# Who asks for the last groups' rows, in what order, and when the dense products begin

### What is the reference?

```python
h = _layernorm(x) * (1 + ca) + sa
x = x + ga * attention(h)          # q, k rms-normed, softmax, sigmoid gate, @ Wo + bo
h = _layernorm(x) * (1 + cb) + sb
rw = softmax(h @ router_w.T)       # 32 experts
vals, idx = top_k(rw, 2)
w_masked = zeros_like(rw).at[arange(T)[:, None], idx].set(vals)
for w_e, W_e in zip(w_masked.T, expert_weights):
    acc = acc + h * w_e[:, None] @ W_e
x = x + gb * acc
```

### Which lines change?

SyncE asks for all four units of the last nine groups, where ScalarE asked for two of each; `load_half`, `load_behind` and `shared` are gone. SyncE's order is four groups, one combination's loads, and then two groups behind each turn's loads, where it was nine groups and then all loads of combinations. GpSimd no longer waits for a product (`ye_ps`) after each gather. `QTURN` is 1 instead of 2: the quarters take turns 1 to 8 and not 2 to 9, on both engines.

```diff
-QTURN = 2
+QTURN = 1
...
-def shared(g):
-
-    return g >= BEHIND[0][1]
...
                 wait(sp, xsT_ps, g - (XB - 1))
-                n = UG // 2 if shared(g) else UG
-                rows = unit_values(mybir.EngineType.SP, chunk, local * UG, n, ROWS_E - UR)
-                for k in range(n):
+                rows = unit_values(mybir.EngineType.SP, chunk, local * UG, UG, ROWS_E - UR)
+                for k in range(UG):
                     sp.dma_start(xs_sb[:, g % XB, k, :], xs_d[chunk.set][bass.ds(rows[k], UR), :]).then_inc(xt_ld[g % XB], 16)
...
-            for group in BEHIND:
+            for group in BEHIND[:XB]:
                 load_group(*group)
             unsaved = [*combined_in(STEPS - 2), *combined_in(STEPS - 1)]
             for i in range(-1, TURNS + FB):
                 turn(i, unsaved)
+                for group in BEHIND[XB + 2 * (i + 1):XB + 2 * (i + 2)]:
+                    load_group(*group)
...
-            done = BEHIND[0][1]
             for n in range(COMBINED, NS):
                 gather(n, range(TOPK * TB))
-                if done + 2 < LAST.base + LAST.groups:
-                    done += 2
-                    gp.wait_ge(ye_ps, done)
...
-            def load_half(chunk, g, local):
-
-                if local == 0:
-                    for i in range(2):
-                        act.wait_ge(scat[i], 16 * TOPK * TB * ((chunk.hi + 1 - i) // 2))
-                    act.wait_ge(lead_st[chunk.set], 16 * lead_stores[chunk.set])
-                    act.wait_ge(table_d, chunk.c + 1)
-                wait(act, xsT_ps, g - (XB - 1))
-                rows = unit_values(mybir.EngineType.Activation, chunk, local * UG + UG // 2, UG // 2, ROWS_E - UR)
-                for k in range(UG // 2):
-                    act.dma_start(xs_sb[:, g % XB, UG // 2 + k, :],
-                                  xs_d[chunk.set][bass.ds(rows[k], UR), :]).then_inc(xt_ld[g % XB], 16)
-
-            def load_behind(i):
-
-                if i + XB < len(BEHIND):
-                    load_half(*BEHIND[i + XB])
...
-                if s == STEPS - 1:
-                    for chunk, g, local in BEHIND[0:XB]:
-                        load_half(chunk, g, local)
...
             rows_in(BEHIND[0][1])
-            load_behind(0)
             for i, (chunk, g, local) in enumerate(BEHIND):
                 if i + 1 < len(BEHIND):
                     rows_in(g + 1)
-                    load_behind(i + 1)
                 rows_back(g)
                 store_group(chunk, g, local)
```

### Where does the old version spend its time?

The page is one execution under the profiler, slowest core; times in us unless marked ns, Lnnn a source line. Parts: engine busy times, 40 slices in busy tenths (PEclk is TensorE's granted clock), DMA queues, the critical chain, the costliest instruction groups (busy, mean ns, idle before and its releaser), DMA issues. The chain is left out here.

```text
span 826.0 us, 23386 instructions
## 1 busy us (share of the span) xinstructions
PE 706.5 (86%) x6334; PEld 488.8 (59%) x6334; DVE 686.1 (83%) x2015; ACT 563.7 (68%) x1300; POOL 507.2 (61%) x846
## 2 busy tenths in 40 slices
PE   4448999999999889999999999888889998765787
PEld 1125566556656556676666666666556665654687
DVE  4658899999999978899999988999999975553687
ACT  2218788887888768888888888777778776462300
POOL 5212346666666656666665677777767776775774
PEclk9559999999999999999999999999999999787999
DMA  2374555656655576777766767777767765798842
GB/s 78 85 202 117 125 151 150 156 148 159 161 150 139 144 178 172 185 190 188 192 187 176 201 195 202 189 191 186 187 176 191 188 163 169 213 270 239 263 117 87
DMA packets 178000, 141.69 MB, mean 172 GB/s; under 512 B 19540, under 2 KB 162612, under 8 KB 177876
## 3 DMA queue, kind: packets, MB, share of 16 engines
q1 hardware_dynamic: 120212, 98.36, 46.3%
q10 hardware_dynamic: 49984, 26.10, 10.8%
q0 software_dynamic: 7680, 15.74, 6.8%
HBM read 81.77 MB, written 57.80 MB: 169 GB/s over the span
## 5 line engine op out<-in xcount | busy, mean ns | idle before, releaser
L1427 DVE TENSOR_REDUCE negmax<-mx_ps 128x2 f32<-128x512 f32 x512 | 341.0, 679 | 46.3 <-PE mx_ps L1967 43.0
L1096 ACT ACTIVATE pr<-st_ps 128x512 f32<-128x512 f32 x512 | 285.1, 602 | 47.4 <-PE st_ps L2002 42.4
L1967 PE MATMUL mx_ps<-k_aug,q_aug 126*128 126x256 bf16 x1024 | 194.0, 278 | 50.9 <-DVE negmax L1427 24.2
L2002 PE MATMUL st_ps<-q_aug,k_aug 128*128 128x256 bf16 x1024 | 177.4, 273 | 0.8 <-DMA q_aug<-mrows 0.4
L1967 PEld LDWEIGHTS mx_ps<-k_aug,q_aug 126*128 126x128 bf16 x1024 | 85.2, 100 | 125.4 <-issue 117.4
L909 POOL DMA_INDIRECT xs_d<-h,slot x120 | 120.4, 1004 | 44.9 <-issue 34.8
L2016 PE MATMUL o_ps<-pr,v_aug 128*32 128x256 f32 x2048 | 137.4, 385 | 7.6 <-ACT pr L1096 5.5
L924 POOL DMA_INDIRECT yg<-ys_d,gidx x120 | 117.1, 975 | 40.2 <-issue 30.9
L2002 PEld LDWEIGHTS st_ps<-q_aug,k_aug 128*128 128x128 bf16 x1024 | 95.7, 97 | 28.7 <-issue 11.7
L2016 PEld LDWEIGHTS o_ps<-pr,v_aug 128*32 128x32 f32 x2048 | 56.3, 109 | 56.0 <-issue 35.8
L784 POOL TENSOR_TENSOR qn<-qkvg,rstd 128x256 f32<-128x256 f32 x64 | 39.2, 638 | 58.9 <-DVE rstd L1343 58.4
(11 more groups left out here) (192 smaller groups left out, 1286.2 us busy)
## 6 DMA issues: line engine op xcount, KB each, us to landing
ys_d<-ys_sb ACTq DMA_DIRECT2D x62, 256.0 KB, 3.6
xs_sb<-xs_d SPq DMA_DIRECT2D x230, 64.0 KB
q_aug<-q_d SPq DMA_DIRECT2D x64, 192.0 KB
mod_o<-mod_d SPq DMA_DIRECT2D x32, 256.0 KB
bias_p<-bias_d SPq DMA_DIRECT2D x32, 200.0 KB, 4.3
q_d<-parts SPq DMA_DIRECT2D x32, 192.0 KB
k_d<-parts SPq DMA_DIRECT2D x32, 192.0 KB
k_aug<-k_d SPq DMA_DIRECT2D x64, 96.0 KB
```

The lines of the kernel that those rows point to most:

```text
L1096: nc.scalar.activation(pr[:, h % PR], st_ps[score_bank(b, h)][:], ACT.Exp, scale=SCALE).then_inc(exp_d, 1)
L1427: v.tensor_reduce(negmax[:, :, h], mx_ps[h % 2][:], AX.X, ALU.max, negate=True).then_inc(mx_d, 1)
L1967: last = t_.matmul(mx_ps[h % 2][:, qc], q_aug[b.par][0:MROW, h, qc * P:(qc + 1) * P], k_aug[b.par][0:MROW, h, :], start=True, stop=True)
L2002: last = t_.matmul(st_ps[score_bank(b, h)][:, kc], k_aug[b.par][:, h, kc * P:(kc + 1) * P], q_aug[b.par][:, h, :], start=True, stop=True)
```

### How long did it take before?

| | |
|---|---|
| median of 3 runs | 826.25 us |
| the profiled execution | 827.71 us, span 826.0 us |
| TensorE, matmuls busy | 706.5 us (86%) |
| VectorE busy | 686.1 us (83%) |
| ScalarE busy | 563.7 us (68%) |
| GpSimd busy | 507.2 us (61%) |
| 745 to 826 us: VectorE waited for a combination's loads | 16.6 us in 2 waits, the longest 12.2 |
| 745 to 826 us: TensorE waited for rows of a group | 6.3 us in 2 waits, the longest 6.1 |
| 745 to 826 us: GpSimd waited for a group's product | 5.5 us, once |
| 745 to 760 us and 760 to 775 us: DMA share | 0.86 and 0.92 |

### What was predicted before the run?

One ordered stream sets the end: TensorE's last nine groups, then quarters alternating with VectorE's multiplications, then leftover combinations. Quarters 0.8 us sooner and one more combination, +1.83 us, give about +1 us: 827.3 us, between 822.5 and 831.5.

### Did it help?

The edit hardly moved the run time (+0.3%).

| | before | after |
|---|---|---|
| median | 827.11 us (34 runs, 823.08 to 830.09) | 828.62 us (34 runs, 825.31 to 834.33) |
| ratio to before | | 1.003, 95% interval 1.0018 to 1.0043 |
| span of the profiled execution | 826.0 us | 830.3 us |

The change is slower by about 0.3%, some 2.5 us by the ratio (the medians lie 1.5 us apart). The profiled execution of the change took 832.0 us, 3.4 us above its median, so its trace shows more than the typical loss. The two profiled executions differ by 4.3 us, of which 1.06 us arose ahead of the changed stretch: TensorE transposed the last image's weights at 748.35 us instead of 747.29. From there to the last dense addition (`v_aug`), which starts at 823.20 us before and 827.50 us after, 75.91 us became 79.15 us.

The account below looks back on a forecast made before the run.

Parts of the forecast that it names:

- two terms of the sum: Kernel's end: quarters ending 0.8 us sooner, and one more combination behind them, +1.83 us; together about +1 us.
- The two removed waits: Last groups: VectorE's 12.23 us before a combination and GpSimd's 5.5 us for a product go; neither should set the end.
- A group costs SyncE 2.36 us: SyncE's row loads: nine groups 21.2 us, other loads and store 3.2 us; last request leaves at about 774.3, lands 777.
- The second quarter starts near 779.5 us, 0.8 us sooner than before: TensorE's dense work: second quarter must wait for the last group, starting near 779.5 us against 780.3 before.
- The quarters then end 0.8 us sooner: End of TensorE's dense quarters: they finish 0.8 us sooner than before.
- Four combinations instead of three follow, +1.83 us: VectorE behind the last quarter: four combinations left over instead of three, adding 1.83 us.
- The rival named in the prediction: Last groups: SyncE keeps the old pace, second quarter 4.8 us sooner, end about 3 us sooner, 823.3; faster by over 0.3%: 0.26.

### Why was the prediction right, and where its sum was off?

The prediction, 827.3 us or about 1 us slower, has the right side and a range (822.5 to 831.5) that held the time (828.62 us). The measured ratio is 1.003 (1.0018 to 1.0043), about 2.5 us. The range was wide enough to hold "no effect" too, and of the two terms of the sum one was right and the other had the wrong sign, so that the number came out near is partly luck.

Terms used here: a group is four loads of rows, turned and multiplied by TensorE; nine are left at the end. A quarter is an eighth of the dense work of two images, and a combination is VectorE's last step for one image. They are done in turns.

**The main cause is that SyncE alone asks for the rows of the last nine groups.** The same kernel, with two of each group's four loads given back to ScalarE, took 1.0005 of before (0.9985 to 1.0024). The change took 1.003, and 1.0048 (1.0021 to 1.0075) in a second measurement. These intervals still overlap a little. Two kernels with the quarters where they were before the change, SyncE's new order and no GpSimd waits, and with no other difference than who asks for the rows, do not: 1.0104 (1.0076 to 1.0132) with SyncE alone, 0.998 (0.9949 to 1.001) with both engines. The traces show the mechanism. From the last transpose of the weights, where the stretch begins, to the last dense addition:

| kernel | us | granted clock, 800 to 810 us |
|---|---|---|
| before | 75.9 | 0.83 |
| with SyncE's new order and without GpSimd's waits | 76.1 | 1.00 |
| the same and quarters a turn sooner | 76.4 | 0.83 |
| the same and SyncE alone asking for rows: the change | 79.2, and 79.9 the second time | 1.00, and 0.90 |

Each is one execution. A low clock halfway through the quarters is worth some 1.6 us, so the steps of a few tenths are not resolved. Only the last step stands out, 2.8 to 3.5 us. In it TensorE's wait for rows went from 6.8 us in 2 waits to 11.6 us in 6.

Point by point:

- *The two removed waits (VectorE's for a combination's loads, GpSimd's for a product) are off the path.* Borne out by the trace as far as one execution can: with VectorE's longest wait for a combination's loads down from 12.2 to 3.6 us and GpSimd's gone, the stretch stayed at 76.1 us. The timed ratio, 0.998 (0.9949 to 1.001), allows anything from no effect to a gain of 0.5%.
- *A group costs SyncE 2.36 us.* Nearly: 16 loads took 9.11 us, 2.28 us a group. The last request was forecast to leave at 774.3 us and left at 776.64. Of the 2.3 us, 0.8 came because the stretch began later. The nine groups took 1.0 us less than forecast, and the combinations' loads and the store among them 3.0 us, as estimated (3.2). What was left out are SyncE's gaps around those loads, 2.7 us in all, the largest 1.36 us before the last group. SyncE reads the rows' numbers into registers there; what else filled the largest is not shown. The last load landed 2.9 us later, 3 being forecast. These issues are the case that the Trainium skill, "DMA: Bandwidth & Descriptors", section "Issuing engines are not separate DMA queues", sets aside: it says that issuing from several engines saves only the issuing time, "which is usually small relative to the DMA itself". The trace agrees for one load alone: its issue held SyncE for 0.51 us (the last group's four took 2.02 us) and it landed 2.9 us later. It differs for a row of loads, which overlap: at the 244 to 275 GB/s of this stretch 64 KB take an estimated quarter of a microsecond, half of the issue's time.
- *The second quarter starts near 779.5 us, 0.8 us sooner than before.* **This is the term that was mis-sized, and it had the wrong sign.** It started at 783.79 us. The 780.3 us that it was set against were themselves too late: they added a full turn of 4.8 us to the first quarter, but in the kernel before the second quarter began at 778.08 us. So by its own rows the forecast was 1.4 us later than before and not 0.8 us sooner, and the measured start was 5.7 us later. Late rows explain 2.5 us of the 4.3 us between 779.5 and 783.79 (last group turned at 779.50, not 777). The rest is TensorE itself: its granted clock was 0.54 from 779 to 785 us, near the 1.2 GHz level, and the last two products took 3.62 us together instead of 1.15 us each. In the second measurement they took 2.45 us at full clock, and the stretch was no shorter, 79.9 us.
- *The quarters then end 0.8 us sooner.* They ended 2.5 us later, at 819.65 instead of 817.18, 1.06 us of it from ahead of the stretch. So 1.4 us remain of the 4.65 us by which the second quarter was late, counted from the stretch's start. By the traces the clock gave most of the rest back: in the kernel before, TensorE had granted 0.72 from 779 to 785 and 0.83 from 800 to 810 us amid the quarters; after the change 1.00 from 785 to 820 us. The second measurement of the change had a low stretch there too, and its quarters ended 2.2 us later than before, both counted from the stretch's start.
- *Four combinations instead of three follow, +1.83 us.* Borne out: they run from 819.65 to 826.99 us, 1.84 us each. With the 1.4 us above this makes the 3.2 us by which the stretch grew. But they are not a loss by themselves: with the quarters back in turns 2 to 9 and the rest of the change kept, three followed and the kernel took 1.0104 (1.0076 to 1.0132). There the earlier quarter fills a hole that the late rows leave; without it the hole is just idle. Why that kernel lost about twice what its trace accounts for stays open.

The rival named in the prediction, rows arriving at the old pace, was built in effect by giving ScalarE its half back. It would have ended 3 us sooner than before; it ended even. It had the second quarter start 4.8 us sooner, again counted from 780.3; in that kernel it started at 778.60 us, 0.5 us later than the true 778.08, since the first quarter sits between the groups on TensorE's ordered list and delays them. The quarters ended 1.4 us sooner, and the fourth combination took that.

The parts also depend on each other. The quarters a turn sooner in the otherwise old kernel took 1.0027 (1.0009 to 1.0045), because the first quarter then waited 3.27 us for a VectorE still standing for a combination's loads, and groups stood behind it. With SyncE's new order that hole is closed, and with the quarters sooner as well the kernel took the 1.0005 above.

### What carries over to other kernels?

Count the loads that each issuing engine has to ask for in a stretch, times its time per issue, and set it beside the pace at which the data are used: an engine that "has little to do" can become the limit when it takes over another's issues. A long wait removed from an engine that is not last is worth nothing until the end of the chain is shown to move. When independent work is moved ahead of the last producers on an in-order engine, look both at what it makes wait and at what is left over at the tail.

### What was not expected of the hardware?

The clock of TensorE moved work by as much as the change did, and in both directions. After the change it was 0.53 from 755 to 761 us and 0.54 from 779 to 785 us, where a pair of products took 3.62 us against 2.30 us at full clock. In the kernel before it was low from 779 to 785 (0.72) and from 800 to 810 us (0.83), where the change had 1.00. A short stop does not always bring it down: in the kernel before, TensorE stood 1.3 to 1.4 us ahead of each of three products between 761 and 770 us, and from 761 to 773 us the granted clock was 1.00. That waiting for rows costs a second time through the clock is thus seen in one trace and not shown as a rule; in the second execution of the change the clock was 1.00 from 779 to 785 us.

The spread of the times is wider than the effect: the kernel before ran from 823.08 to 830.09 us and the change from 825.31 to 834.33 us, and on another chip the kernel before ran from 823.68 to 833.35 us. A loss of 2.5 us is seen only over many runs.
